# Attention over the context, pipelined three batches deep, with q formed on the way

**Trace summary.** One profiled execution on the slowest core, in us unless ns is written; L12 is line 12 of the kernel. 1 busy time (PEld: TensorE's weight loads), 2 busy tenths in 40 slices (PEclk: granted clock), 3 DMA queues, 4 the chain that ended last, 5 costly groups with the idle time before them and its releaser, 6 DMA issues.

```text
span 1608.3 us, 28565 instructions
## 1 busy us (share of the span) xinstructions
PE 1397.6 (87%) x11346; PEld 634.4 (39%) x11346; DVE 1057.7 (66%) x2150; ACT 719.2 (45%) x1047; POOL 226.9 (14%) x169
## 2 busy tenths in 40 slices
PE   4589999999999999936849999997888999999778
PEld 2223333333333333322324454543334545555333
DVE  6897777666667766268779496867644868434642
ACT  2524444554444544365534455552346544453220
POOL 5266555544420000000000000000000000000000
PEclk9679999999899999968978898887899989998879
DMA  6178666565632200001101121111122111111101
GB/s 221 72 272 298 240 215 210 186 220 210 226 143 82 108 0 1 1 26 51 55 26 53 54 80 53 53 53 53 53 79 75 58 53 54 70 63 54 54 35 46
DMA packets 40508, 159.11 MB, mean 99 GB/s; under 512 B 5152, under 2 KB 5536, under 8 KB 38368
## 3 DMA queue, kind: packets, MB, share of 16 engines
q1 hardware_dynamic: 40416, 157.83, 27.2%
HBM read 130.54 MB, written 27.26 MB: 98 GB/s over the span
## 4 chain that ended last, share of the span: by engine, by line
PE 76%; DVE 12%; ACT 7%; issue 3%; POOL 1%; DMA 0%; SPq 0%; DVEq 0%; ACTq 0%; POOLq 0%
PE ps L672 22%; PE ps L533 12%; PE ps L490 7%; PE ps L466 6%; PE ps L518 6%; PE ps L709 4%; PE ps L681 4%; PE ps L595 3%; PE ps L802 3%; PE ps L449 2%; PE ps L866 1%; PE ps L578 1%; DVE wst L1316 1%; DVE arena L1195 1%; DVE arena L1294 1%
## 5 line engine op out<-in xcount | busy, mean ns | idle before, releaser
L933 ACT ACTIVATE arena<-ps 128x1024 f32<-128x1024 f32 (+1 forms) x208 | 211.5, 1024 | 250.7 <-PE ps L518 250.0
L1190 DVE TENSOR_REDUCE arena<-ps 128x1 f32<-128x400 f32 (+1 forms) x512 | 259.2, 567 | 37.8 <-PE ps L490 36.9
L672 PE MATMUL ps<-arena,wh 128*128 128x512 f16 x1024 | 262.2, 415 | 10.6 <-ACT arena L1004 10.6
L672 PEld LDWEIGHTS ps<-arena,wh 128*128 128x128 f16 x1024 | 107.2, 106 | 169.0 <-issue 66.9
L533 PE MATMUL ps<-arena 128*32 128x256 f32 (+1 forms) x1664 | 136.3, 399 | 26.0 <-ACT arena L933 24.8
L490 PE MATMUL ps<-arena 96*128 96x400 f16 (+1 forms) x512 | 147.5, 357 | 0.0
L518 PE MATMUL ps<-arena 104*128 (+2 forms) x416 | 124.5, 387 | 8.7 <-DVE arena L1195 8.7
L533 PE MATMUL ps<-arena,ones 128*32 128x256 f32 (+1 forms) x1664 | 130.0, 383 | 0.0
L1289 DVE TENSOR_TENSOR arena<-arena 128x128 f32<-128x128 f32 x256 | 74.7, 292 | 84.0 <-ACT arena L976 75.6
L672 PE MATMUL ps<-arena,wl 128*128 128x512 f16 x512 | 121.0, 379 | 0.0
L409 POOL TENSOR_TENSOR wl<-wst,wh 128x1024 f16<-128x1024 f32 x52 | 111.7, 2149 | 4.3
(11 more groups left out here) (209 smaller groups left out, 1948.2 us busy)
## 6 DMA issues: line engine op xcount, KB each, us to landing
arena<-in_ctx SPq DMA_DIRECT2D x16, 3202.0 KB, 11.4
wst<-in_w SPq DMA_DIRECT2D x52, 512.0 KB, 7.1
wh<-w SPq DMA_DIRECT2D x46, 512.0 KB, 3.2
wl<-w SPq DMA_DIRECT2D x46, 512.0 KB, 4.1
w<-wh SPq DMA_DIRECT2D x48, 256.0 KB, 4.4
w<-wl SPq DMA_DIRECT2D x48, 256.0 KB, 5.0
x<-in_x SPq DMA_DIRECT2D x8, 256.0 KB, 4.4
out_x<-x SPq DMA_DIRECT2D x8, 256.0 KB, 2.0
```

Source lines behind the costliest of these rows:

```text
L672: last = mm(bank(j), a[:, c, j % 2, :], b[:, c, :], start=(k == 0), stop=(k == 3 * VC - 1))
L933: f(pr[s][0:nk, :].rearrange("p (q n) -> p q n", q=2), ps[0:nk, 2 * s:2 * s + 2, :], ACT.Exp, scale=SC).then_inc(s_exp, 1)
L1190: V.tensor_reduce(mxp[:, i, k:k + 1], ps[:, 5 + p % 3, 0:w], AX.X, ALU.max).then_inc(s_itemfree, 1)
```

**Starting point.**

| what | value |
|---|---|
| three executions | 1592.61, 1604.72, 1605.82 us |
| the profiled execution: time, span | 1610.35 us, 1608.3 us |
| TensorE (PE) busy | 1397.6 us, 87% |
| VectorE (DVE) busy | 1057.7 us, 66% |
| ScalarE (ACT) busy | 719.2 us, 45% |
| GpSimd (POOL) busy | 226.9 us, 14% |
| mean granted TensorE clock | 0.903 of full speed |

**Computes.**

```python
def xattn(q, ctx, w_q, w_kv, w_concat):          # q = layernorm(x): (16, 64, 512); ctx: (16, 1601, 512)
    qh = (q @ w_q).reshape(B, L, 16, 32).transpose(0, 2, 1, 3)
    k, v = split(ctx @ w_kv, 32)                 # one head of k and v for all 16 heads of q
    p = softmax(einsum('bhid,bjd->bhij', qh, k) / sqrt(32))
    return einsum('bhij,bjd->bhid', p, v).transpose(0, 2, 1, 3).reshape(B, L, 512) @ w_concat

x = x + xattn(layernorm(x), ctx, w_q, w_kv, w_concat)
x = x + ssm(layernorm(x), ...)                   # projections, conv, a scan over 64 steps, output projection
x = x + prototype_ffn(layernorm(x), ...)         # two nearest of 32 prototypes
```

**Patch.** All products that prepare a batch (k and v, the turning of v, and q) go through one PSUM bank (`SIDE`), in a fixed order (`uses`). The `s2` scores go through two banks, half a step of 512 columns each, and each half has its own exponential. The `s1` scores go through the four last banks, two at a time as a unit of 802 columns that one reduction reads. While batch b is in its steps, `s1` of batch b + 1 and k and v of batch b + 2 are formed; k and v have three buffers. The q of the first tile (two batches) is formed before the attention, by a split of w_q on ScalarE and VectorE in place of GpSimd; the other seven groups of q follow, one in each of the batches 0 to 6. The loops over pairs of batches are written out.

```diff
-ITEMS = 36
-V_STEP = 2
+UNITS = 16
+ITEMS = UNITS + 1
+UNITS_AT = (2, 2, 2, 1, 2, 2, 2, 1, 1, 1, 0, 0, 0)
+KV_AT, Q_AT, V_AT, TURN_AT = (0, 8), 4, 12, 10
+XG = ((0, 1), (1, 4), (4, 8))
+QG = ((0, 1, 0, 4), (1, 1, 0, 4), (2, 2, 0, 2), (2, 2, 2, 2), (4, 2, 0, 2), (4, 2, 2, 2), (6, 2, 0, 2), (6, 2, 2, 2))
+PVB, SIDE = 2, 3
 DS, AS = 4096.0, 16.0
 LOG1P = [(-1.0) ** (k + 1) / k for k in range(1, 9)]
...
-        ks = [carve(802, F16) for _ in range(2)]
+        ks = [carve(802, F16) for _ in range(3)]
         vt = carve(1602)
-        vv = [carve(KT * DH).rearrange("p (k n) -> p k n", k=KT) for _ in range(2)]
+        vv = [carve(KT * DH).rearrange("p (k n) -> p k n", k=KT) for _ in range(3)]
...
+        uses = [("q", 0), ("kv", 0, 0), ("kv", 0, 1), ("vt", 0), ("kv", 1, 0), ("kv", 1, 1), ("vt", 1)]
+        for b in range(B - 2):
+            uses += [("kv", b + 2, 0)] + [("q", b + 1)] * (b + 1 < len(QG)) + [("kv", b + 2, 1), ("vt", b + 2)]
+        use_no = {use: k for k, use in enumerate(uses)}
...
+            load_x(0)
             weight_piece(0)
             weight_piece(1)
             sp.dma_start(wkv[:, :, :], wkv_in).then_inc(s_wkv, 16)
+            load_x(1)
+            load_x(2)
...
-            for q in range(PIECES):
+            for q in range(2, PIECES):
...
+            def q_products(i):
+                t0, nt, m0, nm = QG[i]
+                wait(pe, s_side, use_no["q", i])
+                pe.wait_ge(s_xlo, t0 + nt)
+                w = nt * P
+                for m in range(nm):
+                    k = 0
+                    for a, b in ((wqh, xah), (wqh, xal), (wql, xah)):
+                        for c in range(DC):
+                            last = mm(bank(SIDE)[:, m * w:(m + 1) * w], a[:, c, (m0 + m) * P:(m0 + m + 1) * P],
+                                      b[:, c, t0 * P:t0 * P + w], start=(k == 0), stop=(k == 3 * DC - 1))
+                            k += 1
                 last.then_inc(s_q, 1)
+            def kv(b, p):
                 if p == 0:
+                    pe.wait_ge(s_ctx[b % 2], 16 * (b // 2 + 1))
+                pe.wait_ge(s_side, use_no["kv", b, p])
                 for c in range(DC):
                     for r in range(2):
                         k0, n = BLK[2 * p + r]
+                        last = mm(ps[64 * r:64 * r + 64, SIDE, 0:n], wkv[:, c, :], ctx[b % 2][:, c, k0:k0 + n],
                                   start=(c == 0), stop=(c == DC - 1))
+                last.then_inc(s_kvp, 1)
             def v_turn(b):
+                pe.wait_ge(s_side, use_no["vt", b])
                 for kt in range(KT):
                     nk = min(P, NKEY - kt * P)
+                    last = nc.tensor.transpose(ps[0:nk, SIDE, 32 * kt:32 * kt + 32], vt[96:128, kt * P:kt * P + nk],
                                                ident[96:128, 96:128])
+                last.then_inc(s_vt, 1)
+            def unit_banks(b, n):
+                wait(pe, s_itemfree, ITEMS * b + n - 1)
+                return 4 + 2 * ((ITEMS * b + n) % 2)
+            def s1(b, n):
+                o = unit_banks(b, n)
+                i, part = divmod(n, 2)
+                if n == 0:
+                    pe.wait_ge(s_kc, 2 * (b + 1))
+                    pe.wait_ge(s_side, use_no["q", q_group(b)] + 1)
+                for e in range(2):
+                    k0 = (KB - 1) * (2 * part + e)
+                    last = mm(ps[:, o + e, 0:KB], qs[0:96, b * 1024 + i * P:b * 1024 + (i + 1) * P], ks[b % 3][0:96, k0:k0 + KB],
+                              start=True, stop=True)
                 last.then_inc(s_item, 1)
...
+            def s2(b, kt, q):
+                n = 2 * (KT * b + kt) + q
+                nk = min(P, NKEY - kt * P)
+                wait(pe, s_exp, n - 1)
+                if kt == 0 and q == 0:
+                    pe.wait_ge(s_itemfree, ITEMS * (b + 1))
+                mm(ps[0:nk, n % 2, :], ks[b % 3][0:104, kt * P:kt * P + nk],
+                   qs[0:104, b * 1024 + q * 512:b * 1024 + q * 512 + 512], start=True, stop=True).then_inc(s_s2, 1)
+            def pv(b, kt):
                 k = KT * b + kt
                 nk = min(P, NKEY - kt * P)
+                pe.wait_ge(s_exp, 2 * k + 2)
                 if kt == 0:
+                    pe.wait_ge(s_side, use_no["vt", b] + 1)
+                    pe.wait_ge(s_vv, b + 1)
                     wait(pe, s_pvfree, b)
+                for h, a in enumerate((vv[b % 3][0:nk, kt, :], ones[0:nk, 0:DH])):
                     for j in range(4):
+                        last = mm(ps[32 * j:32 * j + 32, PVB, 256 * h:256 * h + 256].rearrange("p (c t) -> p c t", c=DC), a,
+                                  pr[k % 2][0:nk, :].rearrange("p (c j t) -> p c j t", c=DC, j=4)[:, :, j, :],
+                                  start=(kt == 0 and h == 0), stop=(kt == KT - 1 and h == 1))
                 last.then_inc(s_pv, 1)
+            x_turn(0)
+            x_turn(1)
+            pe.wait_ge(s_wql, 2)
+            q_products(0)
+            for i in range(2, 8):
+                x_turn(i)
+            pe.wait_ge(s_wkv, 16)
+            kv(0, 0)
+            kv(0, 1)
+            v_turn(0)
+            pe.wait_ge(s_const, 7)
+            for n in range(UNITS):
+                if n == 8:
+                    kv(1, 0)
+                if n == 12:
+                    kv(1, 1)
+                s1(0, n)
+            turn_max(0)
+            v_turn(1)
+            for q in range(2):
+                s2(0, 0, q)
+            for b in range(B):
                 for kt in range(KT):
+                    nb, nkt = (b, kt + 1) if kt + 1 < KT else (b + 1, 0)
+                    n = units_before(kt)
+                    if nb < B:
+                        s2(nb, nkt, 0)
+                    if b + 1 < B and UNITS_AT[kt] > 0:
+                        s1(b + 1, n)
+                    if nb < B:
+                        s2(nb, nkt, 1)
+                    if b + 2 < B:
+                        if kt in KV_AT:
+                            kv(b + 2, KV_AT.index(kt))
+                        if kt == Q_AT and b + 1 < len(QG):
+                            q_products(b + 1)
+                        if kt == V_AT:
+                            v_turn(b + 2)
+                    pv(b, kt)
+                    if b + 1 < B:
+                        if UNITS_AT[kt] > 1:
+                            s1(b + 1, n + 1)
+                        if kt == TURN_AT:
+                            turn_max(b + 1)
...
+            def probs(b, kt):
                 k = KT * b + kt
-                s = (KT * u + kt) % 2
                 nk = min(P, NKEY - kt * P)
                 wait(act, s_pv, k - 1)
-                act.wait_ge(s_s2, k + 1)
-                f(pr[s][0:nk, :].rearrange("p (q n) -> p q n", q=2), ps[0:nk, 2 * s:2 * s + 2, :], ACT.Exp,
-                  scale=SC).then_inc(s_exp, 1)
+                for q in range(2):
+                    n = 2 * k + q
+                    act.wait_ge(s_s2, n + 1)
+                    f(pr[k % 2][0:nk, 512 * q:512 * q + 512], ps[0:nk, n % 2, :], ACT.Exp, scale=SC).then_inc(s_exp, 1)
...
+            for b in range(2):
+                for p in range(2):
+                    for r in range(2):
+                        kv(b, p, r)
+            for b in range(B):
                 for kt in range(KT):
+                    probs(b, kt)
+                    if b + 2 < B:
+                        for p in range(2):
+                            if kt in (KV_AT[p] + 1, KV_AT[p] + 2):
+                                kv(b + 2, p, kt - KV_AT[p] - 1)
+                        if b + 1 < len(QG) and kt in (Q_AT + 1, Q_AT + 2):
+                            j0 = 2 * (kt - Q_AT - 1)
+                            q_hi(b + 1, j0, j0 + 2)
+                    if kt == 3 and b:
+                        attn_hi(b - 1)
+            attn_hi(B - 1)
...
+            def unit_max(b, n):
+                dve.wait_ge(s_item, ITEMS * b + n + 1)
+                o = 4 + 2 * ((ITEMS * b + n) % 2)
+                V.tensor_reduce(mxp[:, n // 2, n % 2:n % 2 + 1], ps[:, o:o + 2, 0:KB], AX.XY, ALU.max).then_inc(s_itemfree, 1)
...
+            for p in range(2):
+                k_lo(0, p)
+            v_copy(0)
+            for i in range(UNITS):
+                unit_max(0, i)
+                if i == 9:
+                    k_lo(1, 0)
+                if i == 13:
+                    k_lo(1, 1)
+            row_max(0)
+            shift(0)
+            v_copy(1)
+            for b in range(B):
+                if b:
+                    finish(b - 1)
+                for kt in range(KT):
+                    if b + 1 < B:
+                        for i in range(units_before(kt), units_before(kt + 1)):
+                            unit_max(b + 1, i)
+                        if kt == TURN_AT - 1:
+                            row_max(b + 1)
+                            shift(b + 1)
+                    if b + 2 < B:
+                        for p in range(2):
```

(155 more changed lines are left out.)

259 lines of the change are left out of this document (90 added, 169 removed).

**Effect.** The kernel now needs 1.2% more time.

The changed kernel takes 1617.55 us (median of four executions, 1607.2 to 1623.99), the kernel before 1598.88 us (median of four): a ratio of 1.012, 95% interval 1.0077 to 1.0163. It is slower by a little over 1%; forecast were 1565 us and a range of 1532 to 1596.

What follows compares the result with a forecast made beforehand. The prediction took TensorE to be the limit in the attention. From 1604.7 us it subtracted 25 us for the start and 15 us for the attention, with nothing changed behind it: 1565 us, range 1532 to 1596.

Steps and rivals of the forecast that it cites:

- The wait for an exponential goes: Attention loop: TensorE waits 1.64 us per period for an exponential; forming k and v a batch earlier should remove it.
- Without that wait and the fall of the clock a period is about 33.5 us, and fifteen periods give up to 39 us: Attention loop: period 36.4 us, about 33.5 without the wait and slowed products (1.03 for 0.64 us); gain up to 39 us.
- q costs about 20 us of products and 5 us of new waits behind the side bank: Attention loop: seven of eight q groups move into the periods, about 20 us at the better clock, plus 5 us waits.
- The start gains 25 us: Before the attention: second half of q (13.37 us) and 13.12 us of idle TensorE leave the path; 25 us taken.
- Behind the attention nothing changes: After the attention, from the output projection on: no change in time.
- The strongest way to a loss: Attention: side bank not empty in time, two more 1.64 us waits per period, 125 us lost, about 1665 us; chance 0.07.

**Why the prediction was wrong.**

The main cause of the slower time: q, formed in the loop, held the one PSUM bank through which all preparation goes (the side bank), and TensorE stood still until VectorE had emptied it. With all of q formed ahead of the attention, the attention took 539.5 us; with q in the loop it took 593.1 us, 53.6 us more. (The first of these also builds some constants later; that alone lengthened the attention by 2 us. Without it the pair is 543.7 and 593.1 us.) The traces split the 53.6 us: TensorE idles 21.7 us longer (42.3 against 20.6), and its k and v products wait 21.1 us in all, seven times, for VectorE to write the low half-precision part of q; the products of q are 7 x 2.8 = 20 us; and about 12 us remain for the same other products at a lower granted clock (0.95 against 0.97 on average). Behind five of the seven waits the sixteen k and v products took 4.6 or 5.6 us in place of 2.9. With the low part of q left out and all products kept, the attention fell to 557.5 us: 21.3 us less idle time, 14.2 us less busy time.

The prediction's steps, one by one (a period is the time from one turning of v to the next):

- **The wait for an exponential goes: right.** TensorE waited 24.8 us for exponentials in the attention before, and 0.3 us after.
- **Without that wait and the fall of the clock a period is about 33.5 us, and fifteen periods give up to 39 us: right for the floor, too much for the gain.** Periods of the changed kernel without q were 33.3 us at their best. But the 39 us were read from one long period, of 36.4 us; eleven of the fifteen took 34.8 to 35.2 us, all of them together 536.9 us, so a floor of 33.5 us leaves at most 34 us. (The sum also used 2.6 us for a period, where 36.4 less 33.5 is 2.9, and 561 us for 16 batches are 35.1 us for one, not about 36.) With all of q ahead, the attention was 22 us shorter than before (539.5 against 561.3 us); 20.6 us of idle time and a clock of 0.97 stayed.
- **q costs about 20 us of products and 5 us of new waits behind the side bank: this is the step that failed.** The products were sized well (2.8 us for each of seven groups). The 5 us of waits, for which the prediction gave no working, were 21 us, and the lower clock added about 12, so q cost 54 us and not 25. The prediction counted q as work of TensorE; it did not follow the bank through ScalarE and VectorE. From the end of the products to the release, ScalarE copies the high part in two pieces, one in each of two steps; then q waits in VectorE's queue, behind maxima (4.3 us after ScalarE was done, in the batch from 188 us on); then VectorE works 3.8 us on q itself.
- **The start gains 25 us: too much.** It gained 14.4 us. Five of the missing 10.6 us are the constants of later stages, which VectorE builds ahead of the first k: moved into the last batch, they let the first keys-on-partitions scores start at 81.3 us in place of 86.3. The rest was not tried by itself; in the trace k and v of a second batch now stand in the start as well.
- **Behind the attention nothing changes: right.** It took 942.9 us against 946.3 us in the profiled executions. In the traces of all the variants this unchanged part took 925.3 to 946.3 us, at a granted clock of 0.90 to 0.88, so a total can move by 20 us without any change; that is why stages are compared here.
- **The strongest way to a loss** was that everything stops behind a side bank that is not empty in time. That named the mechanism, but with two waits of 1.64 us in every period, and a chance of 0.07 for slower by over 1%; it was one wait of 3 us, in the seven periods with q.

Put together, from the traces: 14.4 us gained in the start, 21.8 us gained in the loop without q, 53.6 us lost with q in the loop, and 3.4 us less in the rest give the 14.0 us between the spans.

The pipeline was not needed for its own gain. In the kernel before, moving two of the copies of k and v behind the third exponential cut the wait from 1.6 to 0.6 us a batch and gave 1573.6 us (0.985 of the kernel before, 0.979 to 0.991). The changed kernel reaches the same, and no more that can be told, when q is put last in a batch, its low part taken in two halves, its copy made after the bank is free, and the constants built late: 1569.0 us (ratio 0.984, 0.977 to 0.991). Of these, the order alone (k and v in steps 0 and 4, v turned in 8, q in 9) gave 1582.2 us. The halves, with the copy after the release, changed nothing that can be measured where q stood in its old place (1613.1 us), since VectorE's queue stayed full there.

Open: with q last, in halves and copied after the release, k and v no longer waited for q, yet two of the seven periods with q took 39.7 and 40.8 us. Each of the two holds a wait of the next batch's first scores for the copy of q's rows (2.3 and 1.4 us), and the k and v products behind it take 4.6 and 4.0 us in place of 2.9; what fixes which batches are hit was not taken apart further.

**What to carry to other kernels.**

Cost side work by how long it holds the buffer that all side work shares, from the first product to the last read, with the queue of every engine on the way, and not by its time on the limiting engine: 2.8 us of products held a bank so long that TensorE lost another 3 us and then some clock. Put such work where the engine that empties the buffer is idle, and release the buffer before doing anything that doesn't read it. Before building a deeper pipeline against a wait, try the smallest reordering of what stands ahead of it: here it gave as much as the deeper pipeline did in its best order.

**What the runs showed of the hardware.**

A short wait does not always lower TensorE's clock. In the kernel after, the turning of v waits 0.46 us in a batch at 453.47 us and 0.44 us in a batch at 489.88 us. Behind the first the k and v products keep their 2.91 us, at a granted clock of 1.00 (2.4 GHz). Behind the second they take 4.13 us, at 0.69 on average, and the period that begins there is 34.95 us long, where one without such a fall, from 593.09 us, is 33.31 us. Rows of TensorE from the two batches:

```profile
453.47 0.99 PE L498 MATMUL ps<-ident,arena 32*128 32x32 f32 x13 [0.46 <-DVE arena L1263]
456.28 2.91 PE L489 MATMUL ps<-arena,wkv 128*64 128x401 f32 x16
...
489.88 0.99 PE L498 MATMUL ps<-ident,arena 32*128 32x32 f32 x13 [0.44 <-DVE arena L1263]
...
493.10 4.13 PE L489 MATMUL ps<-arena,wkv 128*64 128x401 f32 x16
```

With q put last every period without q took 33.4 us, with two waits of 0.5 us in it. The second batch above differs from the first also in a wait of 1.83 us at 471.27 us, for a maximum; what decides it was not settled. A sum of waits thus leaves out what the clock adds: in the kernel before, moving two copies took 15 us of idle time out of the attention and another 8 us of busy time; q in the loop cost about 12 us in this way.

VectorE's half-precision copies from SBUF to SBUF wait for a GpSimd operation that has begun before them. The copy of q's rows took 0.68 us alone and 2.54 us where GpSimd's subtraction (TENSOR_TENSOR) ran until 282.89 us; it ended 0.55 us after that. The copy of k's rows took 0.37 us alone and up to 2.3 us in the same way. GpSimd's one-input multiplication (TENSOR_SCALAR) does the same. In the kernel with q last, VectorE's copy and then the only GpSimd operation that had begun before it and still ran:

```profile
242.82 1.32 DVE L1244 COPY arena<-arena 32x2048 f16<-32x2048 f16 x1
```

```profile
242.56 1.04 POOL L429 TENSOR_SCALAR wh<-wst 128x1024 f16<-128x1024 f32 x1
```

The copy ended 0.54 us after the multiplication. A copy of k's rows that began at 100.11 us, before a multiplication at 100.33 us, kept its 0.37 us. The Trainium skill, page "SBUF — State Buffer", section "Who interferes with whom", says that the two engines share one pair of SBUF ports, that a copy in a fast mode contends for it, and that the first to issue has the pair for its whole instruction while the other blocks fully. The traces agree for both operations (0.68 us became 2.54 and 1.32), and for the order: the copy that began first was not delayed.
